# Reordering TensorE in two cross attentions and six local attention layers of one long kernel

## The chip, the cores and the metric

The kernel runs on one core of one Trainium2 chip. The metric is the device time of one execution in microseconds, the median of three runs. The profile is of one execution, by the hardware profiler.

## What is computed

Eight sub-layers run one after the other on `x` [4, 256, 128], each added to `x`; four of them attend to a context `ctx` [4, 1601, 128]. All is float32. Cut to what the change touches:

```python
# L0: 16 heads of 64, key and value = ctx
q = einsum('nkm,hmd->nhkd', layernorm(x), Wq) + bq      # k, v alike from ctx
scores = where(mask, -1e9, q @ k^T / sqrt(64));  y = softmax(scores) @ v;  concat(y) @ Wo + bo
# L1 ffn: six layers of local attention (window 32, 16 heads of 64) and a gated ffn
x = attn_layer(shift_tokens(x), ...) + x;  x = ffn_layer(shift_tokens(x), ...) + x
#   attn_layer: q, k, v = x @ Wqkv; l2norm, scales, rotary on q and k;
#   softmax(8 * q @ k^T over the window's own and the previous 32 keys) @ v; @ Wo
# L2: 16 heads of 8, key and value = ctx
scores = q @ k^T / sqrt(8);  out = softmax(scores) @ v;  out @ Wo^T + bo
```

The other sub-layers (mixtures of experts, two further cross attentions, a quantised ffn) are not touched.

## The kernel before

Each engine has a program of its own, written out by hand in one order; semaphores tie them (`wait_ge`, `then_inc`), and a wait holds everything behind it on that engine. SyncE issues most DMAs.

**First cross attention** (`l0x_*`). A unit of work is a pair of heads of one sequence (4 x 8 = 32 pairs), in two slots, one for each tile of 128 queries: `slot(j, ...)` with `t = j % 2`, even and odd. TensorE makes scores of the 1601 keys in two halves (L627, into banks 0 to 3); VectorE adds the mask and takes the maximum (`masked`, L726); ScalarE takes the exponential in place (`exps`, L818); VectorE divides by the sum (`normal`, L739 and L741). A slot later TensorE transposes these probabilities in seven groups (L649), ScalarE and VectorE copy even and odd groups from PSUM (L833, L756), and the output product (L665) takes the copies. The values of a pair (L612, copies L825 and L749) and the keys and queries of the next pair (L599, L595; copies L812 and L718) lie between. Values and transposes share banks 4 and 5 by turns, bank 6 is the output's, bank 7 the queries'.

**Local layers** (`l1f_*`). One layer walks 64 steps, a head of a sequence each, and three more. In step s TensorE makes the scores of two heads (L1938 and L1940, every other step), the value product of head s-3 (`output`, L1960 to L1962), the transposes of the probabilities of head s-2 (`probs_T`, L1948), and then whatever that step holds of the next sequence's projections (L1882, `values` L1891), their transposes (L1903) and the transposes of finished outputs (`out_T`, L1911). Four heads share one bank for their products; VectorE's `divided` (L2166, L2168) empties it by a division, and the first head of the next four waits for that. L2126 is VectorE's rotation, which frees the banks of `values`. L2308 and L2331 are ScalarE's copies of transposes.

**Third cross attention** (`l2x_*`). All engines walk one list, `l2_walk`. Queries and keys are split into three bfloat16 parts; six DMAs for each half of a head pair stack the key parts (L1057, 96 for a sequence). A quad is four heads, in 28 places `r`; TensorE makes scores for the maxima alone (L1198, reduced by L1303), then the exponents again with the maximum subtracted (L1213), and the products (L1228). The row sums are spread over the partitions by one matmul (L1235), VectorE takes the reciprocal (L1318), and GpSimd multiplies (L1114). L1143 is the key projection, L1167 a folding of the queries, L1182 (`shifted`) their form with the maximum, which GpSimd prepares (L1102 to L1108); L1083 to L1092 are GpSimd's key split for the later sequences.

## Time and profile before

| | us |
|---|---|
| median of three runs (lowest, highest) | 4290.24 (4286.84, 4306.9) |
| profiled execution, its span | 4292.0, 4290.2 |
| first cross attention | 56 to 1037 |
| six local layers | 1391 to 3200 |
| third cross attention | 3200 to about 3690 |
| mean granted TensorE clock over the span | 0.874 |

A row of the page or of a view names the engine, the line of the kernel, the operation, what it writes and reads, and a count. PE is TensorE's matmuls, PEld its weight loads, DVE VectorE, ACT ScalarE, POOL GpSimd, SP SyncE (SPq its DMA issue). A bracket at the end holds the idle time before the instruction and what ended it. The granted clock is a share of 2.4 GHz: 1.00 and 0.50 are its two levels.

### The profile page before, as it was taken

The page shows a single profiled execution, that of the slowest core. Times are in us where ns is not written, and L with a number is a line of the kernel's source. Part 1 is how long each engine was busy: PE and PEld are TensorE (multiplying, and loading weights), DVE is VectorE, ACT ScalarE, POOL GpSimd, SP SyncE. Part 2 cuts the span into 40 slices and gives each one's busy share as a digit, 9 for nine tenths or more (in the row PEclk, how much of TensorE's full clock was granted, in tenths as well). Part 3 has the DMA queues.
Part 4 walks back from the last instruction along what each step waited for, and adds up shares of the span by engine and source line. Part 5 has one row for each costly group of instructions (what it writes and reads, how often), then busy time and mean ns, then how long its engine had stood idle before and what let it go on. Part 6 is the DMA issues. An engine that isn't in the chain of part 4 may idle for free.

```text
span 4290.2 us, 60935 instructions
## 1 busy us (share of the span) xinstructions
PE 3394.5 (79%) x19739; PEld 2151.9 (50%) x19739; DVE 2234.3 (52%) x5449; ACT 2088.6 (49%) x4289; POOL 633.2 (15%) x423
## 2 busy tenths in 40 slices
PE   6888888888766688787787887887867898468888
PEld 4555555555444356455554564554643333136665
DVE  3656666564233554564554555646525776643332
ACT  3444444443344355555564564555543666234433
POOL 1000000000000331331322313314211220000000
PEclk8999999999977788898898898899876998578878
DMA  1000000000000000000000000000001110000000
GB/s 56 12 6 7 9 7 9 8 6 8 27 16 8 26 1 16 12 16 6 7 16 12 1 16 12 1 20 8 1 8 30 28 29 10 5 25 2 2 0 25
DMA packets 41555, 55.08 MB, mean 13 GB/s; under 512 B 6652, under 2 KB 34952, under 8 KB 40424
## 3 DMA queue, kind: packets, MB, share of 16 engines
q1 hardware_dynamic: 41320, 52.16, 4.7%
q8 instruction: 121, 1.98, 0.2%
q14 instruction: 114, 0.93, 0.1%
HBM read 41.47 MB, written 0.52 MB: 10 GB/s over the span
## 4 chain that ended last, share of the span: by engine, by line
PE 37%; DVE 12%; ACT 8%; issue 8%; SPq 1%; POOL 0%; DVEq 0%; ACTq 0%; DMA 0%; POOLq 0%
PE psum L1882 4%; PE psum L283 3%; PE psum L1228 2%; PE psum L263 2%; PE psum L1960 2%; PE psum L1948 2%; PE psum L1924 2%; DVE shared L2126 2%; PE psum L1891 2%; PE psum L1938 2%; ACT shared L2322 2%; PE psum L1198 1%; SPq L1057 1%; PE psum L1903 1%; PE psum L1962 1%
## 5 line engine op out<-in xcount | busy, mean ns | idle before, releaser
L2156 DVE CUSTOM_DVE_ANT_0 shared<-psum,const 128x128 f32<-128x128 f32 (+1 forms) x768 | 204.1, 303 | 427.1 <-PE psum L1940 421.3
L2322 ACT ACTIVATE shared<-shared 128x128 f32<-128x128 f32 (+1 forms) x768 | 380.0, 498 | 80.9 <-DVE shared L2161 80.5
L1810 POOL TENSOR_TENSOR shared<-shared 128x1024 f32<-128x1024 f32 x96 | 225.8, 2352 | 1133.2 <-DVE shared L2126 751.6
L2331 ACT ACTIVATE shared<-psum 128x384 f32<-128x384 f32 x384 | 187.4, 488 | 380.1 <-PE psum L1948 380.1
L833 ACT ACTIVATE shared<-psum 128x512 f32<-128x512 f32 (+1 forms) x256 | 139.0, 543 | 416.7 <-PE psum L649 416.7
L726 DVE CUSTOM_DVE_ANT_0 shared<-psum,shared 128x1024 f32<-128x1024 f32 (+1 forms) x256 | 243.7, 989 | 143.0 <-PE psum L627 143.0
L1960 PE MATMUL psum<-shared 128*128 128x64 f32 x768 | 173.7, 311 | 173.4 <-DVE shared L2168 116.5
L649 PE MATMUL psum<-ident,shared 128*128 128x128 f32 (+1 forms) x1664 | 245.5, 284 | 79.0 <-DVE shared L756 45.9
L1303 DVE TENSOR_REDUCE shared<-psum 128x1 f32<-128x1024 f32 (+1 forms) x256 | 243.3, 983 | 89.4 <-PE psum L1198 85.3
L1882 PE MATMUL psum<-shared 128*128 128x512 f32 x384 | 253.0, 796 | 43.8 <-DVE shared L2126 37.6
L1371 ACT ACTIVATE shared<-psum 128x512 f32<-128x512 f32 (+1 forms) x448 | 230.2, 568 | 104.7 <-PE psum L1213 102.4
L1960 PEld LDWEIGHTS psum<-shared 128*128 128x128 f32 x768 | 130.5, 208 | 276.7 <-DVE shared L2168 117.2
L649 PEld LDWEIGHTS psum<-ident,shared 128*128 128x128 f32 (+1 forms) x1664 | 180.8, 143 | 129.2 <-DVE shared L756 68.0
L627 PE MATMUL psum<-shared 64*128 64x512 f32 (+1 forms) x1024 | 216.6, 528 | 8.4 <-issue 4.5
L756 DVE COPY shared<-psum 128x512 f32<-128x512 f32 x192 | 132.9, 692 | 168.7 <-PE psum L649 168.6
L1948 PE MATMUL psum<-ident,shared 128*128 128x128 f32 x1152 | 215.2, 301 | 0.0
L818 ACT ACTIVATE shared<-shared 128x1601 f32<-128x1601 f32 x128 | 207.0, 1618 | 2.6 <-DVE shared L734 2.6
L2123 DVE TENSOR_TENSOR shared<-psum,shared 128x1024 f32<-128x1024 f32 x96 | 117.6, 1225 | 169.5 <-ACT shared L2298 163.2
L2308 ACT ACTIVATE shared<-psum 128x512 f32<-128x512 f32 x288 | 169.4, 588 | 74.8 <-PE psum L1903 45.2
L665 PE MATMUL psum<-shared 128*64 128x256 f32 (+1 forms) x1664 | 193.6, 382 | 0.0
L1903 PE MATMUL psum<-ident,shared 128*128 128x128 f32 x768 | 124.7, 287 | 69.8 <-ACT shared L2308 53.1
L1962 PE MATMUL psum<-shared 128*128 128x64 f32 x768 | 164.1, 299 | 0.0
(318 smaller groups left out, 7214.4 us busy)
## 6 DMA issues: line engine op xcount, KB each, us to landing
shared<-shared SPq DMA_DIRECT2D x384, 25.0 KB
shared<-in_lqkv SPq DMA_DIRECT2D x6, 1536.0 KB, 6.4
shared<-in_w SPq DMA_DIRECT2D x32, 193.0 KB, 2.4
shared<-in_mask_i SPq DMA_DIRECT2D x4, 800.5 KB, 4.0
shared<-in_ctx SPq DMA_DIRECT2D x4, 768.0 KB
shared<-in_lwo SPq DMA_DIRECT2D x6, 512.0 KB, 4.3
...
```

Source lines behind the costliest of these rows:

```text
L627: out = pe.matmul(k.bank(2 * a + i)[:, 0:m], k.a_qT[r, par, t * P:(t + 1) * P], k.a_kT[r, par, c0 + i * HALF:c0 + i * HALF + m], start=Tru ...
L649: out = pe.transpose(k.bank(4 + g % 2)[0:w, j * P:(j + 1) * P], k.a_p[:, p, a, t * P:t * P + w], k.ident[:])
L726: dve.tensor_tensor_reduce(k.a_p[:, t, a, c0:c0 + w], k.psum[:, 2 * a:2 * a + 2, :].rearrange("p b c -> p (b c)")[:, 0:w], k.a_fillm[:, t, ...
L818: act.activation(k.a_p[:, t, a, 0:C], k.a_p[:, t, a, 0:C], ACT.Exp, bias=k.a_nmax[:, t, a:a + 1], accum_out=k.a_sum[:, t, a:a + 1]).then_i ...
L1303: dve.tensor_reduce(k.b_part_max[:, pair % 2, at:at + 1], k.psum[:, 2 * a:2 * a + 2, :].rearrange("p b c -> p (b c)")[:, 0:w], AX.X, ALU.max)\
L1371: act.activation(k.b_pT[0:w, slot % 3, h, 0:m * S], l2_bank(k, "exps", G, r)[0:w, 0:m * S], ACT.Exp)\
L1810: pool.tensor_tensor(k.qk_tok[:, x], k.rot1[:, x], k.rot2[:, x], ALU.add).then_inc(k.l_added, 1)
L1882: out = pe.matmul(k.bank(5 + c)[:], k.xs_n[:, t * P:(t + 1) * P], k.wqkv[:, w:w + HALF], start=True, stop=True)
L1948: out = pe.transpose(k.bank(2 + h % 2)[:, c * P:(c + 1) * P], k.l_probs[:, h % 4, c * P:(c + 1) * P], k.ident[:])
L1960: pe.matmul(o[:, c:c + LD], k.l_pTs[:, h % 2, 0, :], k.l_vt[:, s, 0, v], start=True, stop=True)
L1962: pe.matmul(o[:, S + c:S + c + LD], k.l_pTs[:, h % 2, 2, :], k.l_vt[:, s, 1, v], start=False, stop=True)\
L2322: out = act.activation(k.l_probs[:, h % 4, o:o + w], k.l_masked[:, h % 4, c:c + w], ACT.Exp, bias=k.l_nmax[:, h % 4, t:t + 1], scale=k.l_r ...
```

## The change

Three places.

*First cross attention*: values and transposes use three banks (4, 5, 7) by turns, and the queries go into the free half of bank 6. ScalarE copies all four value groups, VectorE none. In an even slot TensorE sets each output group between the transposes three groups on; the odd slot holds no output any more but the keys in two parts, with the transposes between, and the queries behind them. VectorE's and ScalarE's slots follow: the exponentials of an odd slot come after the copies of the keys.

*Local layers*: in every step with `step % 4 == 3`, the one whose value product belongs to the first head of four, that product goes to the end of TensorE's step.

*Third cross attention*: the mean of the norm comes ahead of the keys; the keys wait for their own weights alone; the split of the first sequence's keys is GpSimd's, chunk by chunk; the eight folding constants and the ones are made by VectorE; 18 of the 96 first stacking DMAs are issued by ScalarE; scores are set between the exponents on the other 64 rows; the sums are gathered in eight columns, inverted there, spread by eight matmuls into tiles of 32 columns, and VectorE multiplies from PSUM.

The diff, cut to its core:

```diff
+A_BANKS = [4, 5, 7]
+A_ACT, A_DVE = (0, 2, 4, 6), (1, 3, 5)
...
+    def queries(G, par, n, done=None):
+        pe.wait_ge(k.a_q, G + FREE)
+
+        pe.wait_ge(k.a_o, G - 1 + FREE)
+        if done is not None:
+            pe.wait_ge(k.res, RES["l0x"] + 2 + done)
+        pe.matmul(k.bank(6)[:, S:2 * S], k.w0[:, par, 0:P], k.xn[:, seq(n)], start=True, stop=True)\
+          .then_inc(k.a_q_psum, 1)
...
     def values(G, par, s):
...
+            if g < 3:
+                copied(s - 2, (6, 4, 5)[g])
             else:
-                pe.wait_ge(taken, 2 * G + 1 + FREE)
+                pe.wait_ge(k.a_v, NG * G + 1 + FREE)
+            bank = k.bank(A_BANKS[g % 3])
...
-    def output(G, par, s, n, tiles):
-        for t in tiles:
...
+        for g in groups:
+            if g == 0:
                 pe.wait_ge(k.a_o, G + FREE)
+                pe.wait_ge(k.a_v, NG * (G + 1) + FREE)
                 pe.wait_ge(k.res, RES["l0x"] + 1 + n)
...
+            copied(s, g)
+            t0, m = A_GROUPS[g]
+            for t in range(t0, t0 + m):
+                w = min(P, C - t * P)
+                for a in range(2):
+                    r = slice(a * L0_D, (a + 1) * L0_D)
+                    out = pe.matmul(k.bank(6)[r, 0:S], k.a_v_tok[0:w, par, t, r], k.a_pT[0:w, t, a, :],
+                                    start=(t == 0), stop=(t == KT - 1))
+            if g == len(A_GROUPS) - 1:
                 out.then_inc(k.a_pv, 1)
...
             scores(G, par, s, t, 0)
         if t == 0:
+
             if new:
                 values(G, par, s)
                 scores(G, par, s, t, 1)
             if back:
-                transposes(s - 1, 1, range(len(A_GROUPS)), G if new else None)
-            if pv:
-                output(G - 1, 1 - par, s - 1, n, range(A_SPLIT))
+                of = G if new else None
+                transposes(s - 1, 1, (0, 1, 2), of)
+                for g in range(len(A_GROUPS)):
+                    output(G - 1, 1 - par, s - 1, n, (g,))
+                    if g + 3 < len(A_GROUPS):
+                        transposes(s - 1, 1, (g + 3,), of)
             return
-        if pv:
-            output(G - 1, 1 - par, s - 2, n, range(A_SPLIT, KT))
+        if back:
+            transposes(s - 1, 0, (0, 1, 2))
         if new:
             scores(G, par, s, t, 1)
         if edge and j == 5:
             projected(n)
+        if following and edge and j == 3:
+            pe.wait_ge(k.a_ctx_ready, n + 2)
         if back:
-            transposes(s - 1, 0, range(4))
+            transposes(s - 1, 0, (3, 4))
         if following:
-            if edge and j == 3:
-                pe.wait_ge(k.a_ctx_ready, n + 2)
-            keys(G + 1, 1 - par, s + 1, n + 1 if edge else n)
+            keys(G + 1, 1 - par, s + 1, n, (0, 1))
         if back:
-            transposes(s - 1, 0, range(4, len(A_GROUPS)))
+            transposes(s - 1, 0, (5,))
+        if following:
+            keys(G + 1, 1 - par, s + 1, n, (2, 3))
+            queries(G + 1, 1 - par, n + 1 if edge else n, n if edge and j == 5 else None)
+        if back:
+            transposes(s - 1, 0, (6,))
 
     pe.wait_ge(k.a_ctx_ready, 1)
-    keys(0, 0, 0, 0)
+    keys(0, 0, 0, 0, range(NC))
+    queries(0, 0, 0)
     l0_slots(pe, slot)
...
+            if back:
+                normal(s - 1, 1, 1)
             if new:
-                values_odd(G, par)
                 masked(s, t, 1)
                 largest(s, t)
             if back:
-                copies(s - 1, 1, (1, 3, 5))
+                copies(s - 1, 1, (1, 3))
             if new:
                 normal(s, t, 0)
+            if back:
+                copies(s - 1, 1, (5,))
+            if new:
+                normal(s, t, 1)
             return
         if pv:
             out(G - 1, pair + (j // 2 - 1))
+        if back:
+            copies(s - 1, 0, (1,))
         if new:
             masked(s, t, 1)
...
+            copies(s - 1, 0, (3, 5))
         if following:
             queries(G + 1, 1 - par)
-        if back:
-            copies(s - 1, 0, (5,))
         if new:
             normal(s, t, 0)
...
         act.activation(k.a_p[:, t, a, 0:C], k.a_p[:, t, a, 0:C], ACT.Exp, bias=k.a_nmax[:, t, a:a + 1],
                        accum_out=k.a_sum[:, t, a:a + 1]).then_inc(k.a_exp, 1)
 
-    def values_even(G, par):
-        for g in (0, 2):
-            t0, m = GROUPS[g]
+    def values(G, par):
+        for g, (t0, m) in enumerate(GROUPS):
...
-                           ACT.Copy).then_inc(k.a_v_even, 1)
+            act.activation(k.a_v_tok[0:w, par, t0:t0 + m, :],
+                           k.bank(A_BANKS[g % 3])[0:w, 0:m * P].rearrange("p (t d) -> p t d", t=m),
+                           ACT.Copy).then_inc(k.a_v, 1)
...
     def slot(j, Q, n, pair, new=True, back=True, pv=True, following=True, edge=False):
         s, G, t, par = 2 * Q + j, Q + j // 2, j % 2, j // 2 % 2
         if t == 0:
             if new:
-                values_even(G, par)
+                values(G, par)
             if back:
-                copies(s - 1, 1, (0, 2, 4, 6))
+                copies(s - 1, 1, (0, 2))
             if new:
                 exps(s, t, 0)
+            if back:
+                copies(s - 1, 1, (4,))
+            if new:
                 exps(s, t, 1)
+            if back:
+                copies(s - 1, 1, (6,))
             return
         if back:
-            copies(s - 1, 0, (0, 2))
-        if new:
-            exps(s, t, 0)
+            copies(s - 1, 0, (0, 2, 4))
         if following:
             keys(G + 1, 1 - par)
         if back:
-            copies(s - 1, 0, (4, 6))
...
+L2_SHARED = 3
+L2_SCORES = (0, 1, 4, 5, 6, 9, 10, 13, 14, 15, 18, 19, 20, 23, 24, 27)
...
+    take("mean")
     for c in range(3):
         take("keys", 0, c)
-    take("norm")
+    take("var")
     take("keys", 0, 3)
+    for c in range(NC):
+        take("key_parts", 0, c)
     take("queries", 0)
     take("queries", 1)
-    take("split")
+    take("query_parts", 0)
     take("fold", 0)
     take("fold", 1)
+    take("loads")
     take("bias")
+    take("query_parts", 1)
     for i in range(L2_AHEAD):
         scores(i)
...
-            for i in range(16):
-                if i * L2_SLOTS // 16 == r:
-                    scores(16 * (G + 1) + L2_AHEAD + i)
+            if r in L2_SCORES:
+                scores(l2_scores_at(G, r))
             if 0 <= G < L2_QUADS:
                 take("exps", G, r)
             if r % 4 == 0:
...
                     take("products", slot // len(L2_GROUPS), slot % len(L2_GROUPS))
             if r == 6 and G >= 1:
                 take("summed", G - 1)
-            if r == 11 and G >= 1:
+            if r == 10 and G >= 1:
+                take("sums", G - 1)
+            if r == 15 and G >= 1:
                 take("spread", G - 1)
-            if r == 16 and G >= 4 and G % 4 == 0:
+            if r == 19 and G >= 4 and G % 4 == 0:
                 take("y", G // 4 - 1)
...
+    sp.dma_start(k.b_const[:], k.d.const2).then_inc(k.x_ld, 16)
+    sp.dma_start(k.b_wo[:], k.d.w2o).then_inc(k.x_ld, 16)
...
-        sp.wait_ge(k.b_key_parts, 1 if n == 0 else 1 + n * NC)
+        sp.wait_ge(k.b_key_parts, (n + 1) * NC)
...
-            for a in range(2):
+            for a in range(1 if n == 0 and p < L2_SHARED else 2):
...
-    pool.wait_ge(k.w2x_ld, 48)
-    for p in range(L2_PAIRS):
-        pool.tensor_scalar(k.b_fold[:, p, :], k.b_const[:, 0:PM2], k.b_const[:, PM2 + p:PM2 + p + 1], None,
-                           ALU.mult).then_inc(k.b_set, 1)
-        if p == 1:
-            pool.memset(k.b_v[:], 1.0).then_inc(k.b_set, 1)
-    pool.wait_ge(k.b_set, L2_SET["all"])
+    pool.wait_ge(k.b_set, 4)
...
-    def divided(G):
-        if G % 4 == 0 and G:
-            pool.wait_ge(k.b_full, l2_place("y", G // 4 - 1) + 1)
-        pool.wait_ge(k.b_dve, l2_taken("spread", G))
-        pool.tensor_tensor(k.b_on[:, G % 4, :], k.b_o[:, G % 2, :], k.b_inv[:, G % 2, :], ALU.mult).then_inc(k.b_on_ready, 1)
-
...
     def exps(G, r):
         g, h = divmod(r, 4)
...
+        t0, m = L2_GROUPS[g]
+        i = l2_scores_at(G, r) if r in L2_SCORES else 16 * L2_QUADS
+        beside = i < 16 * L2_QUADS
+        if beside:
+            scores_wait(i)
         bank = ring("exps", G, r)
...
+        for b in range(2):
+
+            if beside:
+                scores_part(i, b)
+            if b < m:
+                exps_part(G, r, bank, t0 + b)
 
...
+    def sums(G):
+
+        bank = ring("sums", G)
+        pe.wait_ge(k.b_o_ready, G + 1)
+        for t in range(2):
+            out = pe.matmul(bank[:, 4 * t:4 * t + 4], k.b_o[:, G % 2, t * P:(t + 1) * P], k.b_const[:, SEL2:SEL2 + 4],
+                            start=True, stop=True)
+        out.then_inc(k.b_full, 1)
+
     def spread(G):
         bank = ring("spread", G)
-        pe.wait_ge(k.b_o_ready, G + 1)
-        pe.matmul(bank[:, 0:S], k.b_const[:, SEL2:SEL2 + P], k.b_o[:, G % 2, :], start=True, stop=True).then_inc(k.b_full, 1)
+        pe.wait_ge(k.b_dve, l2_taken("sums", G))
+        for t in range(2):
+            for i in range(4):
+                out = pe.matmul(bank[32 * i:32 * i + 32, t * P:(t + 1) * P],
+                                k.b_inv[:, G % 2, 4 * t + i:4 * t + i + 1].to_broadcast([P, 32]), k.ident[:],
+                                start=True, stop=True)
+        out.then_inc(k.b_full, 1)
...
+    def mean():
...
+        for p in range(L2_PAIRS):
+            dve.tensor_scalar(k.b_fold[:, p, :], k.b_const[:, 0:PM2], k.b_const[:, PM2 + p:PM2 + p + 1], None,
+                              ALU.mult).then_inc(k.b_folds, 1)
+        dve.memset(k.b_v[:], 1.0).then_inc(k.b_folds, 1)
+
...
+    def sums(G):
+        dve.wait_ge(k.b_full, l2_place("sums", G) + 1)
+        dve.reciprocal(k.b_inv[:, G % 2, :], l2_bank(k, "sums", G)[:, 0:8]).then_inc(k.b_dve, 1)
+
     def spread(G):
+        if G % 4 == 0 and G:
+            dve.wait_ge(k.b_full, l2_place("y", G // 4 - 1) + 1)
         dve.wait_ge(k.b_full, l2_place("spread", G) + 1)
-        if G >= 2:
-            dve.wait_ge(k.b_on_ready, G - 1)
...
+            act.wait_ge(k.b_key_parts, n * NC)
...
+    def loads():
+
+        act.wait_ge(k.b_key_parts, NC)
+        for p in range(L2_SHARED):
+            if p >= 2:
+                act.wait_ge(k.b_kst_ld[p % 2], l2_loaded(0, p) - L2_LOADS)
+            for block, (part, _) in enumerate(STACK):
+                to, frm = 64 + block * L2_D, (2 * p + 1) * L2_D
+                act.dma_start(k.b_kst[to:to + L2_D, 0, p, :], k.b_kp[frm:frm + L2_D, part, :])\
+                   .then_inc(k.b_kst_ld[p % 2], 16)
...
                 scores(n, h)
-            if step >= 3:
+
+            if step >= 3 and step % 4 != 3:
...
                     hidden_out(0)
+            if step % 4 == 3:
+                output(*divmod(step - 3, LH))
         out_T(NB - 1, 0, 0)
```

## Rows read from the trace of the kernel before

**Rows 1.** the page's first line and busy time, share and instructions of each engine

```profile
span 4290.2 us, 60935 instructions
PE 3394.5 (79%) x19739; PEld 2151.9 (50%) x19739; DVE 2234.3 (52%) x5449; ACT 2088.6 (49%) x4289; POOL 633.2 (15%) x423
```

**Rows 2.** windows: stretch, its length, engines' busy time, TensorE clock, DMA share, GB/s

```profile
56.00:1037.00 981.00, 852.10 (x5545) 550.50 (x5546) 588.90 (x1218) 435.74 (x639) 30.12 (x9) 1.00 0.03 8
1745.00:2030.00 285.00, 223.04 (x1213) 152.74 (x1211) 155.87 (x471) 160.22 (x411) 79.17 (x31) 0.86 0.04 11
```

**Rows 3.** timeline (start, us, engine, line, operation, [idle, releaser]), first stage, one pair

```profile
261.42 2.19 PE L627 MATMUL psum<-shared 64*128 64x512 f32 x8 [0.17 <-issue]
...
263.59 1.22 DVE L726 CUSTOM_DVE_ANT_0 shared<-psum,shared 128x1024 f32<-128x1024 f32 x1 [1.32 <-PE psum L627]
...
269.38 1.09 PE L649 MATMUL psum<-ident,shared 128*128 128x128 f32 x8
...
270.73 0.66 PE L649 MATMUL psum<-ident,shared 128*128 128x128 f32 x4 [0.25 <-ACT shared L833]
...
287.17 0.47 DVE L718 TENSOR_SCALAR shared<-psum,shared 128x256 f32<-128x256 f32 x1
...
291.16 0.43 PE L649 MATMUL psum<-ident,shared 128*65 128x128 f32 x2 [0.44 <-ACT shared L833]
291.53 2.07 PE L627 MATMUL psum<-shared 64*128 64x512 f32 x8
```

**Rows 4.** groups by line and shape, 120 to 963: busy, mean ns, idle before

```profile
L649 PE MATMUL psum<-ident,shared 128*128 128x128 f32 x1335 | 192.9, 281 | 55.2 <-DVE shared L756 41.1 <-ACT shared L833 14.1
...
L612 PE MATMUL psum<-shared 128*65 128x128 f32 x54 | 11.7, 298 | 35.6 <-DVE shared L749 35.6
```

**Rows 5.** groups by line, local layers, 1391 to 3170

```profile
L1960 PE MATMUL psum<-shared 128*128 128x64 f32 x768 | 173.7, 311 | 173.4 <-DVE shared L2168 116.5 <-ACT shared L2331 54.4
```

**Rows 6.** timeline, a local layer, value products behind the division

```profile
2125.13 0.43 PE L1960 MATMUL psum<-shared 128*128 128x64 f32 x2 [2.71 <-DVE shared L2168]
...
2150.45 1.29 DVE L2126 TENSOR_TENSOR shared<-psum,shared 128x512 f32<-128x512 f32 x2
...
2151.88 0.69 DVE L2168 TENSOR_TENSOR shared<-psum,shared 128x512 f32<-128x512 f32 x1
...
2152.63 0.43 PE L1960 MATMUL psum<-shared 128*128 128x64 f32 x2 [1.55 <-DVE shared L2168]
...
2153.35 0.49 PE L1948 MATMUL psum<-ident,shared 128*128 128x128 f32 x3
2153.68 3.51 PE L1891 MATMUL psum<-shared 128*128 128x512 f32 x4
...
2169.39 0.44 PE L1960 MATMUL psum<-shared 128*128 128x64 f32 x2 [1.39 <-DVE shared L2168]
...
2172.72 0.49 PE L1938 MATMUL psum<-shared 64*128 64x128 f32 x4 [1.68 <-ACT shared L2308]
```

**Rows 7.** windows, a local layer and the last stage, columns as in rows 2

```profile
2154.00:2156.00 2.00, 2.00 (x3) 0.68 (x2) 1.57 (x3) 1.39 (x5) 0.56 (x2) 0.50 0.00 0
...
3984.00:3986.00 2.00, 2.00 (x12) 2.00 (x10) 0.12 (x1) 1.43 (x4) 0.00 (x0) 0.50 0.00 0
```

**Rows 8.** timeline, start of the third cross attention

```profile
3203.27 5.42 PE L1143 MATMUL psum<-ctxT,w2x 128*128 128x512 f32 x6 [5.56 <-DMA shared<-in_w2o]
...
3227.91 17.44 SPq L1057 DMA_DIRECT2D shared<-shared  x26
...
3237.71 1.04 PE L1198 MATMUL psum<-shared 48*128 48x512 bf16 x4 [6.93 <-DMA shared<-shared]
...
3302.22 0.40 PE L1182 MATMUL psum<-shared 128*128 128x128 bf16 x2 [6.75 <-POOL shared L1108]
```

**Rows 9.** instructions of one line: shortest/median/longest ns, first and last start

```profile
L1318 DVE RECIPROCAL shared<-psum x16: 1757/1758/1758, 3319.9 to 3671.2; 128x256 f32<-128x256 f32 x16
...
L2161 DVE SCALAR_TENSOR_TENSOR shared<-shared x384: 160/163/2062, 1460.4 to 3152.4; 128x2 f32<-128x2 f32 x192
```

247 lines of the change are left out of this document (127 added, 120 removed).

## The prediction

> **What bounds the kernel now.** I read the busy line first, then the windows by stage, the groups by line in two stages, and last the timeline of one stretch of each. The busy line has TensorE at 3394.5 of 4290.2 us [rows 1]. No engine is full, so what counts in each stage is the wait that TensorE meets in its own order; the three edits all reorder TensorE.
>
> The first cross attention runs at the full granted clock, with TensorE busy 852.10 of 981.00 us; VectorE has 588.90 and ScalarE 435.74, so neither is a limit [rows 2]. One head pair (two slots) lasts from 261.42 to 291.53, 30.11 us, and there are 32 [rows 3]. The waits in it are all of one sort: two PSUM banks are filled by turns, and TensorE waits until a copy has emptied one. Over 28 pairs the full transposes waited 55.2 us and the last value tile 35.6 [rows 4], 1.97 and 1.27 a pair; the last transposes add .44 [rows 3], so 3.7 a pair. A wait costs more than its idle: four transposes behind a wait take .66 us, eight in a row 1.09 [rows 3], so each start pays about .66 - .43 = .23, taken as .2. The pair whose rows I read has seven waits (the first and the last on transposes stand there, at 270.73 and 291.16): 3.7 + 7 x .2 = **5.1 us a pair**. Without them a pair would be 25.0.
>
> In the six local attention layers the dearest group is the value product: 173.4 us of idle, 116.5 of it behind VectorE's division L2168 [rows 5], 19.4 a layer. The product of the first head of a group of four needs the bank that the division of the group before empties. The granted clock is .86 there [rows 2], and it drops after such waits: the product waits 1.55 and starts at 2152.63, and from 2154 to 2156 the clock is .50 [rows 6, 7].
>
> The third cross attention starts late (first scores at 3237.71, after 6.93 of waiting for the copies of the keys [rows 8]), stalls once for 6.75 us [rows 8], and then runs one quad of heads each (3671.2 - 3319.9) / 15 = 23.4 us, by the first and last of its 16 reciprocals [rows 9].
>
> **The change part by part.** *First cross attention.* A third bank joins the ring, and score, value, key and output matmuls are set between transposes. At most this gives back all 5.1 us of a pair. What becomes late instead, by my reading of the new order:
> - scores of the second half in an odd slot were behind 28 output matmuls; now they are behind three groups of transposes, 12 x .136 = 1.6 us by the eight in 1.09, while VectorE needs 1.22 for each of two masked copies [rows 3]: 2 x 1.22 - 1.6, about .75 us late.
> - the projection of the queries now comes last but one group, so the next scores wait for its copy, .47 [rows 3]: .5 us.
> - ScalarE's exponentials of an odd slot move behind its copies of the keys, so VectorE stands at their normalisation with the next masked copy queued behind it: .45 us, and the keys of the other half wait .25 for a bank.
> - output (half-width tiles) and transposes (full tiles) now alternate: 11 more switches of shape a pair. The one row that shows such a switch has .17 us of idle [rows 3]; others show none. I take .1: 1.1 us.
>
> ScalarE gets two more copies of 512 columns a pair and VectorE loses them; with 435.74 of 981 us busy that is hidden, and costs nothing while ScalarE's copies stand ahead of its exponentials, as they do. New waits and switches: .75 + .5 + .45 + .25 + 1.1 = 3.05. Net 5.1 - 3.05, about 2.05 us, x 32 = **-66 us**. The ends: nothing new appears, 32 x 5.1 = -163; all old waits return elsewhere and the switches stay, 32 x 1.1 = +35. I stay near the middle because a reordering keeps each chain of producer and consumer, only under other cover.
>
> On the switches a rule stands against this edit: the Trainium skill, TensorEngine Tiling (Array Packing), section Key Properties, says that changing the tiling mode drains TensorE. The .17 row agrees in kind. If every switch cost that row, the edit would lose .8 us a pair more, 25 us in all.
>
> *Local layers.* The product of every fourth step moves behind the transposes of the probabilities and whatever else the step holds. What covers the wait decides, and that differs by step. In the third of the four (2152.63) the step still holds three transposes (.33, from 2153.35 to 2153.68) and a value projection; but the rotation that frees the projection's banks (L2126) ends only .14 before the division begins (2150.45 + 1.29 to 2151.88), so some .35 of waiting stays and 1.2 of 1.55 are hidden [rows 6]. In the fourth (2169.39) the key transposes come forward, and with them the copy that the next scores wait 1.68 for [rows 6]; of its 1.39 I take three quarters, 1.07, since the wait differs between the sequences. In the first (2125.13, 2.71 of wait) and the second there is only the transposes' .33. A layer: 3 x 1.2 + 3 x 1.07 + 6 x .35 + .3 (the last sequence has one short wait, partly hidden) = 9.2; six layers, 55 us. The clock: four 512-column matmuls at .50 take 3.51 us [rows 6, 7] and would take half at the full clock; if two of these falls a layer go, 2 x 1.75 x 6 = 21. Together **-75 us**. No instruction is added; VectorE and ScalarE run the same queues, and the moved product must only be done when the copy two heads on fills its buffer, one step later. The ends: 0, if TensorE waits for the same division a little later, and 116.5 + 3 x 21 = -180.
>
> *Third cross attention.* Four things. (a) The keys need only their weights, not the constants, whose last load held TensorE for 5.56 us [rows 8]; the split of the first keys moves to GpSimd by chunk, and half of the first three pairs' copies moves to ScalarE's queue. SyncE issues these copies at 17.44 / 26 = .67 us each from 3227.91 [rows 8]; twelve fill a pair, so six from each queue save 4 us, and the split ends earlier. First scores 10 us earlier; ends 0 and 14. (b) GpSimd's wait for all 96 copies (64 us of issue) ends some 20 us earlier with 18 fewer issues on SyncE and the earlier start; the stall of 6.75 [rows 8] goes. (c) The reciprocal of 256 columns (1.76 us [rows 9]) becomes one of 8 columns and a product read from PSUM, about 1.2 less on VectorE, against eight matmuls of 128 columns on TensorE in place of one of 256: at .11 each (three in .33 [rows 6]) +.4 to +.8. (d) Scores alternate with exponential products on the other half of the rows. (c) and (d) I put at -1.0 us a quad, 16 us; ends -1.76, the whole reciprocal on the path, and +.8, the matmuls alone on it. Sum 10 + 7 + 16 = **-33 us**, ends -49 (14, 7 and 16 x 1.76) and +6 (the start gives nothing, 16 x .8, less the 7 of the stall).
>
> The folding constants (8 operations) move from GpSimd to VectorE, at the time GpSimd splits the keys. A two-column VectorE operation in the layers takes .163 us in the median and 2.062 at worst [rows 9]. The Trainium skill, Advanced Engine Details and Errata, section VectorE Performance Modes, says that VectorE's second port is shared with GpSimd and the two block each other. By that rule eight operations could lose 8 x 1.9 = 15 us, more than the 10 of (a), and the forecast would be 10 us later.
>
> **The sum.** -66 - 75 - 33 = -174 from the profiled 4292.0 (span 4290.2 [rows 1] and 1.8 around it): 4118. The median of the runs is 1.8 below the profiled time: **4116 us**.
>
> **The rivals.**
> - *Handed on*: in the first cross attention the new waits and switches eat the 5.1 us, and in the layers only the direct 55 us come, because the clock falls at other idle places (another 54.4 us of those products' idle is behind ScalarE [rows 5]). For it: every copy is still on its chain. 4290 - 0 - 55 - 33 = 4202 us.
> - *All of it*: three banks are enough, no new wait appears and only the switches stay (32 x (5.1 - 1.1) = -128), and the whole 116.5 goes: 4290 - 128 - 116 - 33 = 4013 us. Against it: the steps with only .33 us of cover.
> - *Slower, by the clock of the first cross attention*: its seven waits a pair keep TensorE below continuous work now, and it holds the full clock [rows 2]. Packed, it may lose it: in the last stage the clock stands at .50 from 3984 to 3986 in a stretch where TensorE is never idle [rows 7]. At a mean of .75 a pair takes 25.0 / .75 + 1.95 = 35.3 us, 5.2 more than now, +165; less the 108 of the other two parts this is +57: 4347 us. It decides below .79. Against it: 981 us at 1.00 with 87% busy.
> - *No effect*: the order changes and the same chains end last, 4285 us. Against it: the rows show cover for at least the third and fourth steps.
>
> **How the numbers follow.** Forecast .60, handed on .18, all of it .12, slower by the clock .05, no effect .05. The likeliest gives 4116. The range reaches from about the middle of the scatter of all of it, 4020, to handed on with half the full price of the switches above it, 4215; it leaves out some .06 below and .10 above with what lies past handed on. A measurement tells about .5% (21 us) from no change. Faster by more: .60 + .18 + .12 = .90; within: .05; slower: .05.
>
> **What would show it.** The first stage should last about 915 us in place of 981 at a clock of 1.00, the waits on L756 and L749 nearly gone, new ones at the scores (on the masked copy and the queries). In the layers the product's wait for the division should fall from 116.5 to some 50 us, and the clock rise above .86. In the third cross attention the first scores should follow the first key product by some 24 us in place of 34.4 (3203.27 to 3237.71 [rows 8]), and the 6.75 us stall be gone. Wrong would be: a clock under .95 in the first stage, a new wait of over 1 us a slot there, or an unchanged idle sum of the value products.

## The result, and the profile after

The changed kernel has a median of 4125.53 us (4114.40 to 4135.82) against 4293.83 for the kernel before, measured beside it: a ratio of 0.9604, with a 95% interval of 0.9566 to 0.9643. The prediction was 4116 us. The profiled execution went from 4292.0 to 4135.82 us, which is the slowest of the four after the change: the two profiles differ by 156 us, the medians by 168.

The page of the changed kernel, its first line and the engines' busy time, answers to [rows 1]:

```profile
span 4134.0 us, 61789 instructions
PE 3360.2 (81%) x20027; PEld 2141.6 (52%) x20027; DVE 2214.0 (54%) x5410; ACT 2119.7 (51%) x4353; POOL 623.3 (15%) x414
```

TensorE has 288 more matmuls and is busy 34 us less, so some ran faster. I cut both traces at the same events: the first stage whole; the layers from their first scores to their last value product; the third cross attention from there to its last output projection, its last 428 to 440 us (from the first scores on) also alone. Windows of the kernel before, columns as in [rows 2]: layers, then third cross attention from its first scores.

```profile
1458.20:3159.30 1701.10, 1348.44 (x7253) 918.62 (x7253) 936.17 (x2823) 967.46 (x2469) 481.80 (x184) 0.87 0.03 9
3237.70:3677.70 440.00, 387.63 (x3450) 162.16 (x3450) 284.33 (x324) 257.09 (x538) 72.20 (x192) 0.87 0.14 23
```

The same of the changed kernel, with its first stage ahead:

```profile
56.90:968.20 911.30, 884.27 (x5542) 555.02 (x5542) 563.91 (x1154) 465.56 (x702) 31.58 (x9) 0.99 0.03 8
1390.70:3023.00 1632.30, 1303.05 (x7253) 904.96 (x7253) 953.21 (x2823) 968.85 (x2469) 481.65 (x184) 0.89 0.03 9
3090.70:3518.70 428.00, 365.27 (x3738) 158.50 (x3738) 266.08 (x341) 259.59 (x540) 60.40 (x176) 0.91 0.14 23
```

| stage, us | before | after | difference | predicted |
|---|---|---|---|---|
| first cross attention | 979.7 | 911.3 | -68 | -66 |
| layers | 1701.1 | 1632.3 | -69 | -75 |
| third cross attention, from the layers' end | 518.3 | 495.6 | -23 | -33 |

**First cross attention.** A pair now lasts from 334.36 to 362.36, 28.00 us in place of 30.11 [rows 3]. Timeline of TensorE in the changed kernel (start, us, line, [idle, releaser]); L643 are the scores, L663 the transposes, L679 the output, L599 the keys:

```profile
253.59 1.53 PE L663 MATMUL psum<-ident,shared 128*128 128x128 f32 x12
255.05 1.08 PE L679 MATMUL psum<-shared 128*64 128x256 f32 x8
256.07 0.66 PE L663 MATMUL psum<-ident,shared 128*128 128x128 f32 x4
...
263.55 1.99 PE L643 MATMUL psum<-shared 64*128 64x512 f32 x8
...
267.01 2.44 PE L643 MATMUL psum<-shared 64*128 64x512 f32 x8
...
270.31 1.99 PE L599 MATMUL psum<-shared 128*128 128x512 f32 x4
...
272.57 1.20 PE L599 MATMUL psum<-shared 128*128 128x512 f32 x4
...
334.36 2.09 PE L643 MATMUL psum<-shared 64*128 64x512 f32 x8 [0.44 <-DVE shared L742]
...
362.36 2.19 PE L643 MATMUL psum<-shared 64*128 64x512 f32 x8 [0.57 <-DVE shared L742]
```

The waits of [rows 4] are gone. In their place the second-half scores of an odd slot take 2.44 us (without a delay by the mask 1.30, as experiment e7 shows), the keys come in two pieces, 1.99 and 1.20, and the first scores wait about half a microsecond for the queries' copy (L742). From 253.59 to 263.55 transposes and output alternate, with nine changes of tile shape between them where the kernel before has one.

**Layers.** The list of TensorE's waits over the layers (line, what was waited for: us in total, times, longest), kernel before. L1960 is the product, L1903 the transposes, L1938 the scores:

```profile
PE psum L1960 <- DVE shared L2168: 116.5, 72, 2.7
...
PE psum L1903 <- ACT shared L2308: 49.0, 61, 3.0
PE psum L1938 <- ACT shared L2308: 31.0, 20, 1.7
...
PE psum L1903 <- DVE shared L2145: 14.7, 12, 2.2
```

and of the changed kernel, where L2069 is the product, L2012 the transposes, and L2020 are the transposes of finished outputs:

```profile
PE psum L2012 <- ACT shared L2420: 73.1, 81, 3.0
...
PE psum L2069 <- DVE shared L2280: 36.9, 17, 2.4
PE psum L2012 <- DVE shared L2257: 36.9, 18, 2.5
...
PE psum L2020 <- ACT shared L2420: 24.6, 22, 1.4
```

The wait for the division fell by 79.6 us, from 72 times to 17. But the transposes' two waits grew from 63.7 to 110.0: TensorE reaches the next ring earlier and waits there. Length less busy time in the windows above is what counts: idle fell from 352.7 to 329.3, only 23 us. The other 45 of the 69 are the same 7253 matmuls taking less time, at a granted clock of .89 in place of .87.

**Third cross attention.** Its first scores come 24.6 us after the first key projection (3066.03 to 3090.67), as forecast, but they are not what follows next. Timeline of the changed kernel, ScalarE, TensorE and VectorE, at the start of the stage:

```profile
3083.89 13.71 ACTq L1450 DMA_DIRECT2D shared<-shared  x18
...
3097.65 0.63 ACT L1438 ACTIVATE shared<-shared 128x512 bf16<-128x512 f32 x1 [13.38 <-DMA shared<-shared]
...
3090.67 1.04 PE L1240 MATMUL psum<-shared 48*128 48x512 bf16 x4 [6.38 <-DMA shared<-shared]
...
3101.59 0.66 PE L1240 MATMUL psum<-shared 48*128 48x512 bf16 x2 [9.88 <-DVE shared L1389]
...
3098.32 0.69 DVE L1342 TENSOR_TENSOR shared<-shared 128x512 f32<-128x512 f32 x1 [13.05 <-ACT shared L1438]
...
3100.32 3.86 DVE L1389 TENSOR_REDUCE shared<-psum 128x1 f32<-128x1024 f32 x4
```

The 18 stacking DMAs hold ScalarE's queue for 13.71 us. Behind them stands its half of the second split of the queries (L1438), for this VectorE waits 13.05 us, and behind that on VectorE stands the maximum of the first scores (L1389), which TensorE awaits for 9.88. So 10 us were won at the scores and most of them lost one step further on.

### The profile page after: what moved, and what is told of

Same layout as the page of the kernel before. It is cut to its first block, busy times and chain, and to the rows that moved or that the text cites. A ratio compares the mean times of both kernels' runs of the same rounds, so it can differ in the third digit from the quotient of the medians.

```text
span 4134.0 us, 61789 instructions
## 1 busy us (share of the span) xinstructions
PE 3360.2 (81%) x20027; PEld 2141.6 (52%) x20027; DVE 2214.0 (54%) x5410; ACT 2119.7 (51%) x4353; POOL 623.3 (15%) x414
## 4 chain that ended last, share of the span: by engine, by line
PE 37%; DVE 12%; ACT 10%; issue 8%; POOL 1%; ACTq 0%; SPq 0%; DVEq 0%; DMA 0%; POOLq 0%
PE psum L1991 3%; PE psum L283 3%; PE psum L1292 3%; PE psum L263 2%; ACT shared L2434 2%; PE psum L2033 2%; PE psum L2069 2%; PE psum L2057 2%; ACT shared L2420 2%; DVE shared L2238 2%; PE psum L2012 2%; PE psum L1240 2%; PE psum L2047 2%; PE psum L2071 1%; PE psum L2000 1%
## 5 line engine op out<-in xcount | busy, mean ns | idle before, releaser
L1389 DVE TENSOR_REDUCE shared<-psum 128x1 f32<-128x1024 f32 (+1 forms) x256 | 243.5, 986 | 104.7 <-PE psum L1240 101.1
L1991 PE MATMUL psum<-shared 128*128 128x512 f32 x384 | 233.0, 739 | 43.7 <-DVE shared L2238 37.5
L643 PE MATMUL psum<-shared 64*128 64x512 f32 (+1 forms) x1024 | 252.0, 532 | 18.7 <-DVE shared L742 16.2
L663 PE MATMUL psum<-ident,shared 128*128 128x128 f32 (+1 forms) x1664 | 243.5, 282 | 8.6 <-DVE shared L765 7.7
L663 PEld LDWEIGHTS psum<-ident,shared 128*128 128x128 f32 (+1 forms) x1664 | 184.0, 142 | 106.9 <-issue 41.4
L2069 PE MATMUL psum<-shared 128*128 128x64 f32 x768 | 165.3, 300 | 89.6 <-ACT shared L2443 51.2
L2012 PE MATMUL psum<-ident,shared 128*128 128x128 f32 x768 | 128.9, 293 | 116.0 <-ACT shared L2420 77.2
L679 PE MATMUL psum<-shared 128*64 128x256 f32 (+1 forms) x1664 | 215.3, 389 | 0.0
L2069 PEld LDWEIGHTS psum<-shared 128*128 128x128 f32 x768 | 126.4, 204 | 157.0 <-ACT shared L2443 76.3
L2012 PEld LDWEIGHTS psum<-ident,shared 128*128 128x128 f32 x768 | 91.8, 149 | 177.6 <-issue 85.5
```

Source lines behind the costliest of these rows:

```text
L643: out = pe.matmul(k.bank(2 * a + i)[:, 0:m], k.a_qT[r, par, t * P:(t + 1) * P], k.a_kT[r, par, c0 + i * HALF:c0 + i * HALF + m], start=Tru ...
L663: out = pe.transpose(k.bank(A_BANKS[g % 3])[0:w, j * P:(j + 1) * P], k.a_p[:, p, a, t * P:t * P + w], k.ident[:])
L1389: dve.tensor_reduce(k.b_part_max[:, pair % 2, at:at + 1], k.psum[:, 2 * a:2 * a + 2, :].rearrange("p b c -> p (b c)")[:, 0:w], AX.X, ALU.max)\
L1991: out = pe.matmul(k.bank(5 + c)[:], k.xs_n[:, t * P:(t + 1) * P], k.wqkv[:, w:w + HALF], start=True, stop=True)
L2012: out = pe.transpose(k.bank(7)[:, c * P:(c + 1) * P], k.qk_tok[:, x, (4 * g + c) * P:(4 * g + c + 1) * P], k.ident[:])
L2069: pe.matmul(o[:, c:c + LD], k.l_pTs[:, h % 2, 0, :], k.l_vt[:, s, 0, v], start=True, stop=True)
```

## The experiments

Each ratio is to the kernel before, run beside it, with its 95% interval.

**The parts alone.** The kernel before with the hunks of one of the three places only.

```diff
# e1: A_BANKS, l0x_* only    # e2: the moved output() only    # e3: l2x_*, l2_walk only
+A_BANKS = [4, 5, 7]
...
-            if step >= 3:
+            if step >= 3 and step % 4 != 3:
...
+L2_SHARED = 3
```

> Only the first cross attention has the new order; the local layers and the third cross attention are as before. Theory (the three parts add up, as the stages of the two traces suggest): its stage, first scores to last addition of the value bias, falls from 980 to about 911 us, the total by 66 to 70 us, and the two other stages keep their length within 5 us. Rival (the parts interact, for instance over the clock of what follows): the total moves by less than 50 us, or a later stage by more than 10.

> Only the moved value product of the local layers. Theory A (the waits): the total falls by 65 to 72 us, and the idle ahead of TensorE's matmuls in the layers by as much. Theory B (mostly the clock, as the trace of the changed kernel suggests): the total falls by the same 65 to 72, but the idle sum of TensorE in the layers by only about 25, and the busy time of the same 7253 matmuls by about 45.

> Only the third cross attention is changed. Theory (three parts add up): the total falls by about 22 us, all of it between the end of the layers and the end of this stage. Rival: more, up to 33, if the earlier stages' changes cost it something.

Measured: 0.9873 (0.9830 to 0.9915), 0.9855 (0.9814 to 0.9895), 0.9928 (0.9902 to 0.9954). The three gains, 1.27, 1.45 and .72%, sum to 3.44% against 3.96% together, a difference that the intervals leave open. In us they are 55 (37 to 73), 62 (45 to 80) and 31 (20 to 42). The first stage of e1 lasts 911.3 us as expected, but its whole gains less than the 66 to 70 expected. In the layers of e2 the idle falls by 29 us and the busy time by 25, so the idle is near theory B's 25 and the clock's part smaller than its 45. e3 gains more than the 22 of its theory, as its rival said. Windows of the layers in e1 (old layers), and of the layers and the third cross attention in e2 (new layers, old cross attention):

```profile
1390.20:3081.20 1691.00, 1339.04 (x7253) 917.55 (x7254) 942.62 (x2823) 968.47 (x2469) 481.54 (x184) 0.87 0.03 9
```

```profile
1461.10:3108.40 1647.30, 1323.74 (x7253) 920.68 (x7254) 952.98 (x2823) 963.33 (x2469) 481.70 (x184) 0.88 0.03 9
3184.60:3604.70 420.10, 366.18 (x3450) 156.17 (x3450) 283.75 (x324) 256.40 (x538) 71.88 (x192) 0.92 0.14 24
```

Two things follow. Unchanged layers last 1689 to 1703 us in four kernels (before, e1, e3, e11), changed ones 1615 to 1647 in eight (after, e2, e4, e6 to e9, e12): the layers gain 42 to 88, whichever two are set side by side, and the scatter is that of the clock: TensorE idles 352 to 353 us in the four and 319 to 329 in the eight, so waits are some 23 to 35 us of the gain in any pair, while the busy time of the same matmuls runs from 1337 to 1350 and from 1291 to 1324. And the *old* third cross attention takes 420.1 us at a clock of .92 in e2, against 440.0 at .87 in the kernel before: 20 us of that stage come and go with the clock, in the same code.

**What in the first cross attention pays.** e6 keeps the third bank but sets all transposes ahead of all outputs in the even slot; e7 keeps the interleaving and gives the odd slot two output groups as cover for the mask, and its keys in one piece.

```diff
# e6
-                for g in range(len(A_GROUPS)): ...
+                transposes(s - 1, 1, range(len(A_GROUPS)), of)
+                output(G - 1, 1 - par, s - 1, n, range(len(A_GROUPS)))
# e7
-                for g in range(len(A_GROUPS)):
+                for g in range(5):
...
+        if pv:
+            output(G - 1, 1 - par, s - 2, n, (5, 6))
         if new:
             scores(G, par, s, t, 1)
...
+            transposes(s - 1, 0, (3, 4, 5))
...
+            keys(G + 1, 1 - par, s + 1, n, (0, 1, 2, 3))
```

> The changed kernel, but in the even slots of the first cross attention all seven groups of transposes come first and then all output groups, with three banks as in the change. It tells the third bank from the alternation. If the third bank gives nearly all: the stage lasts 905 to 920 us (911 in the change), as the waits for copies that come back are outweighed by ten fewer switches a pair (10 x .115 x 32 = 37 us). If the alternation is needed: the transposes wait for copies again (ScalarE's copy of group 4 stands behind an exponential of 1.6 us), 1.5 us or more a pair, and the stage lasts 950 to 970 us.

> The changed kernel with the last two output groups of a pair moved into its odd slot, behind the first three groups of transposes, and the sixth group of transposes ahead of the keys. Theory (in the changed kernel the second half of the odd slot's scores is 1.1 us late behind VectorE's masked copy, and the keys .8 late behind the next): both waits shrink, and the stage falls from 911 to 870 to 890 us. Rival (VectorE's own chain of masks, normalisations and copies paces the pair by now): the waits move to the next scores or to the transposes, and the stage stays within 5 us of 911.

Measured: e6 0.9558 (0.9507 to 0.9610), first stage 898.0 us; e7 0.9519 (0.9469 to 0.9568), first stage 873.1. Timeline of TensorE in e6, columns as above:

```profile
249.86 2.01 PE L663 MATMUL psum<-ident,shared 128*128 128x128 f32 x16
...
252.45 1.31 PE L663 MATMUL psum<-ident,shared 128*128 128x128 f32 x10 [0.58 <-DVE shared L769]
253.69 5.84 PE L679 MATMUL psum<-shared 128*64 128x256 f32 x52
259.46 1.99 PE L643 MATMUL psum<-shared 64*128 64x512 f32 x8
```

e6 makes eight fewer changes of tile shape a pair, gets one wait of .58 back, and its stage is 13.3 us *shorter* than that of the changed kernel, and shorter than either theory had it: the interleaving of the even slot costs more than it hides. What pays is the rest of the edit, the third bank with the copies that moved to ScalarE and the new odd slot; no run separates these. The price of a change of shape: one more transpose in a row takes (1.53 - .66) / 8 = .109 us and one more output (5.84 - 1.08) / 44 = .108, so 26 and 52 of them need 8.45 us. The block lasts 263.55 - 253.59 = 9.96 us interleaved, 1.51 more, with ten changes counting the last one to the scores: .15 us each. Here it lasts 259.46 - 249.86 = 9.60, of which two changes are .3, and the rest, .85, is the price of the one wait, .58 of idle and the restart behind it. Eight changes at .15 are 1.2 us, more than the .85 that they hide. The TensorE timeline of e7 at the odd slot:

```profile
256.25 1.52 PE L679 MATMUL psum<-shared 128*64 128x256 f32 x12
257.70 1.30 PE L643 MATMUL psum<-shared 64*128 64x512 f32 x8
...
260.30 2.92 PE L599 MATMUL psum<-shared 128*128 128x512 f32 x8
```

Twelve output matmuls ahead of the second-half scores cover the mask: 1.30 us in place of 2.44. The mask's 1.14 by 32 pairs are 36.5 of the 38 us that the stage is shorter than that of the changed kernel, as its theory expected. The keys in one piece gain about .1: from the first to what follows the last they take 263.06 - 260.30 = 2.76 us, and 3.29 - .44 = 2.85 in the changed kernel (270.31 to 273.60, less four transposes). There they alternate with transposes of the same tile shape, twice for that .1, so the .15 goes with the change of shape and not with the alternation as such.

**Is it the wait or the clock, in the layers?** e5 is the kernel before with eight transposes of the identity into an unused quarter of a bank, ahead of the waiting product of every fourth step (13 places a layer). No wait is taken away; only TensorE's idle is filled.

```diff
+            if step % 4 == 3 and (n < NB - 1 or h == 3):
+                pe.wait_ge(k.l_pT, i * (NB * LH) + (step - 3) + 1 + FREE)
+                for _ in range(8):
+                    pe.transpose(k.bank(2)[:, 3 * P:4 * P], k.ident[:], k.ident[:])
             if step >= 3:
```

> The kernel before, with the value product where it was, and eight transposes of the identity into an unused quarter of a bank (their result is not used) ahead of each of the 72 waits for the division, as soon as the copy of that head is done. No wait is shortened; TensorE only works in place of part of the idle. Theory (two thirds of the layers' gain is the granted clock, which idle stretches of one to three microseconds lower): the busy time of the other 7253 matmuls in the layers falls by 20 us or more from 1348, the granted clock rises above .87, and the layers get 10 to 40 us shorter than 1701. Rival (the gain is the hidden waits): the layers keep 1690 to 1705 us or get longer by the added work.

Measured: 0.9948 (0.9917 to 0.9979), 9 to 36 us of the whole; layers 1667.6 us, 21 to 35 under the four kernels with the same order. The window of the layers in e5:

```profile
1459.10:3126.70 1667.60, 1364.25 (x7878) 952.55 (x7878) 947.32 (x2823) 969.40 (x2469) 482.00 (x184) 0.90 0.03 9
```

Two groups of e5 by line (count | busy us, mean ns | idle before); the second is the added work:

```profile
L1882 PE MATMUL psum<-shared 128*128 128x512 f32 x368 | 217.1, 721 | 31.6 <-DVE shared L2130 31.4
...
L2014 PE MATMUL psum<-ident 128*128 128x128 f32 x624 | 88.6, 287 | 16.3 <-ACT shared L2335 10.5
```

and the first of these groups in the kernel before:

```profile
L1882 PE MATMUL psum<-shared 128*128 128x512 f32 x368 | 238.6, 784 | 30.6 <-DVE shared L2126 30.4
```

With 624 useless matmuls added, the stage is shorter: the same 368 projections take 721 ns each in place of 784, at a clock of .90 in place of .87. All the other matmuls together are busy 1364.25 - 88.6 = 1275.7 us in place of 1348.44. In these layers an idle TensorE costs a second time, through the clock of what follows.

**The start of the third cross attention.** e4 is the changed kernel with the second split of the queries taken later, behind the first maxima. e8 is e4 with GpSimd's split of the next sequence's keys also moved to the end of its 28 places, and e11 does this last alone to the kernel before.

```diff
# e4 and e8
-    take("query_parts", 1)
     for i in range(L2_AHEAD):
...
+            if G == -1 and r == 20:
+                take("query_parts", 1)
# e8 and e11
-                if r in (9, 12, 22, 25):
-                    take("key_parts", G // 4 + 1, (9, 12, 22, 25).index(r))
+                if r in (20, 22, 24, 26):
+                    take("key_parts", G // 4 + 1, (20, 22, 24, 26).index(r))
```

> The changed kernel with one step of the third cross attention later: the split of the second half of the queries, which is not needed before the third sequence, comes at place 20 of the first round and no longer ahead of the first scores. Theory (VectorE's first reduction is held by that split, which waits for ScalarE behind its 18 DMA issues): the first reduction comes about 8 us earlier after the first scores (1 us in place of 9.6), and the whole is 6 to 9 us faster than the changed kernel, 4117 to 4120. Rival (the copies of the keys pace the start anyway): the first reduction comes earlier but later pairs wait for their copies, and the time stays at 4125.

> As the run with the late split of the queries, and GpSimd's key split of the later sequences moved from places 9, 12, 22, 25 to 20, 22, 24, 26 of its round, behind the small steps that the shifted queries wait for. Theory (what the earlier start gave was handed on to GpSimd, which stands at the end of the 96 stacking DMAs with those steps behind it, 5.2 us): that wait of TensorE is gone, the third cross attention lasts about 488 us from the end of the layers in place of 493.8, and the whole 4110 to 4114. Rival: another wait takes its place, 4118.

> The kernel before, with one edit: GpSimd's key split of the later sequences of the third cross attention at places 20, 22, 24, 26 of its round in place of 9, 12, 22, 25. Theory (what the third cross attention gained in the change is its one stall of 6.8 us and the half clock behind it, not the reciprocal, the alternation or the start): the stall goes, the granted clock of the stage rises from .87 to about .91, and the stage with its start falls from 518 to 490 to 500 us. Rival (the other edits bring the gain): 508 to 518 us.

Measured: e4 0.9582 (0.9548 to 0.9615), stage 493.8 us; e8 0.9580 (0.9530 to 0.9631), stage 490.5; e11 1.0004 (0.9978 to 1.0030), stage 525.1. Timeline of e4, TensorE and GpSimd:

```profile
3082.28 0.66 PE L1241 MATMUL psum<-shared 48*128 48x512 bf16 x2 [1.29 <-DVE shared L1390]
...
3128.51 0.61 POOL L1113 CAST shared<-shared 128x512 bf16<-128x512 f32 x1 [16.41 <-DMA shared<-shared]
...
3136.90 0.40 PE L1222 MATMUL psum<-shared 128*128 128x128 bf16 x2 [5.21 <-POOL shared L1138]
```

The wait of 9.88 becomes 1.29, which confirms what held VectorE: the first maximum comes 68.4 us behind the layers' end in place of 77.3. But GpSimd then arrives earlier at its key split, stands 16.41 us for the last stacking DMAs, and the stall of [rows 8] is back with 5.21. Moving that split as well (e8) takes the stall away. The first reciprocal, a place that every version passes, comes 141.5 us behind the layers' end in the changed kernel, 137.1 in e4 and 130.1 in e8. The length of the stage doesn't show these gains: e6 and e7, whose code for it is the changed kernel's own, take 490.4 and 493.8 us and the changed kernel 495.6, so the 493.8 of e4 and the 490.5 of e8 are within the scatter, and the intervals of the whole overlap too.

In e11 the stall is gone from the old code as well, and the time is unchanged. Windows from the first maximum to the first reciprocal, and from there to the last, of the kernel before, the changed kernel and e11:

```profile
3238.80:3319.90 81.10, 66.08 (x368) 26.47 (x369) 46.22 (x56) 25.85 (x54) 15.43 (x36) 0.62 0.20 32
3319.90:3671.20 351.30, 316.76 (x3071) 133.02 (x3069) 236.31 (x268) 231.24 (x484) 56.04 (x155) 0.93 0.13 21
```

```profile
3100.30:3164.50 64.20, 55.70 (x369) 23.14 (x369) 45.50 (x57) 25.16 (x53) 15.44 (x36) 0.74 0.18 29
3164.50:3512.90 348.40, 303.73 (x3342) 132.10 (x3341) 218.68 (x284) 233.16 (x486) 44.97 (x140) 0.96 0.13 22
```

```profile
3242.90:3311.20 68.30, 59.47 (x368) 24.06 (x369) 46.02 (x55) 25.87 (x54) 15.45 (x36) 0.70 0.19 31
3311.20:3682.10 370.90, 337.99 (x3072) 137.64 (x3071) 236.61 (x267) 232.49 (x485) 55.79 (x155) 0.87 0.13 21
```

Up to the first reciprocal, removing the stall in e11 does win its idle and the clock with it: 12.8 us, of which 6.2 are idle and 6.6 the same 368 matmuls at .70 in place of .62. Behind it e11 loses 19.6 us again, at a clock of .87 in place of .93. So the theory, that the whole stage gets shorter by the stall and the clock, falls. Why the clock is lower there, the runs leave open.

**The alternation of scores and exponents.** e12 is the changed kernel with both score parts issued ahead of the exponents of a place.

```diff
-        for b in range(2):
-
-            if beside:
-                scores_part(i, b)
-            if b < m:
-                exps_part(G, r, bank, t0 + b)
+        if beside:
+            scores_part(i, 0)
+            scores_part(i, 1)
+        for b in range(m):
+            exps_part(G, r, bank, t0 + b)
```

> The changed kernel, with the alternation of the third cross attention undone: at each place both parts of the scores come first and then the exponents, as in the kernel before, at the same places. In the five runs with the old code of that stage it lasted 496 to 525 us at a granted clock of .84 to .92, in the eight with the new code 488 to 496 at .90 to .92. Theory (the alternation keeps TensorE's work dense on both halves of its rows, and with it the clock): the stage with its start lasts 505 us or more, its clock is under .89. Rival (the alternation does nothing, and the clock gain comes from the other edits, the reciprocal or the start): 490 to 497 us at .90 to .92.

Measured: 0.9607 (0.9576 to 0.9638), against 0.9604 with it; the stage took 500.5 us at .89, between the two theories. The four-quad stretches, from one reciprocal to the fourth after it, where the clock was full, settle more. Windows of the kernel before, of the changed one, and of e12:

```profile
3415.56:3511.26 95.70, 86.31 (x867) 38.00 (x867) 70.99 (x81) 64.85 (x136) 20.91 (x52) 1.00 0.16 27
```

```profile
3268.58:3365.47 96.89, 84.36 (x939) 37.63 (x938) 66.20 (x86) 65.37 (x137) 17.95 (x48) 1.00 0.16 27
```

```profile
3161.41:3258.35 96.94, 84.41 (x939) 37.82 (x938) 66.19 (x86) 65.28 (x137) 18.03 (x48) 1.00 0.17 28
```

At the same full clock four quads take 95.70 us before and 96.89 and 96.94 after. The alternation gives .05 us in four quads. What else the edit changes there, the new reciprocal with its eight matmuls and the new places of the scores, gains nothing: VectorE has 5 us less to do, and the stretch is 1.2 us longer.

**A version that beats both.** e9 is e8 with the first cross attention put together anew from e6 and e7: in the even slot the outputs in two blocks of 8 and 32 matmuls, in the odd slot the last 12 as cover, and the queries ahead of the keys, so that their copy is early. e10 adds to e9 the filling of e5 in three steps of each layer.

```diff
# e9
+                transposes(s - 1, 1, (0, 1, 2, 3), of)
+                output(G - 1, 1 - par, s - 1, n, (0,))
+                transposes(s - 1, 1, (4, 5, 6), of)
+                output(G - 1, 1 - par, s - 1, n, (1, 2, 3, 4))
...
             queries(G + 1, 1 - par, n + 1 if edge else n, n if edge and j == 5 else None)
+            keys(G + 1, 1 - par, s + 1, n, (0, 1, 2, 3))
# e10, besides
             if step % 4 == 3:
+                if h in (3,) and (n < NB - 1 or h == 3) and step > 3:
+                    pe.wait_ge(k.l_pT, i * (NB * LH) + (step - 3) + 1 + FREE)
+                    for _ in range(8):
+                        pe.transpose(k.bank(2)[:, 3 * P:4 * P], k.ident[:], k.ident[:])
```

> Built on the run with the late key split. First cross attention: in an even slot four groups of transposes, the first output group, the other three groups, output groups 1 to 4; in an odd slot output groups 5 and 6 behind the first three groups of transposes, then the queries ahead of the keys, the last two groups of transposes behind them. Theory (two things are left in the stage: the switches of shape, about .115 us each, and the next scores' wait for the queries, .5 us): with some eight switches fewer a pair (29 us) and that wait gone (21 us) the stage falls from the 873 of the run with the split output to 820 to 850 us, the whole to 4030 to 4060. Rival (another chain, ScalarE's copies of the keys or VectorE's masks, takes the place): 860 to 880.

> As the run before it, and in the local layers eight transposes of the identity (their result is not used) ahead of the moved product in the first step of four, where the trace of the changed kernel still shows 36.9 us of waiting for the division in 17 places. Theory (an idle stretch of two microseconds costs a stretch at half clock behind it): the layers get 8 to 20 us shorter than in the run without. Rival (the clock falls for other reasons by now): within 5 us of it.

Measured: e9 4053.58 us, 0.9436 (0.9407 to 0.9465); e10 4027.59 us, 0.9366 (0.9335 to 0.9396), which is .9366 / .9604 = .975 of the changed kernel. Windows of e9, first stage and layers, and of e10, layers:

```profile
56.80:904.60 847.80, 834.82 (x5542) 564.95 (x5542) 563.90 (x1154) 450.00 (x702) 30.10 (x9) 0.99 0.03 9
1325.90:2941.00 1615.10, 1291.01 (x7253) 895.81 (x7254) 952.69 (x2823) 964.16 (x2469) 481.63 (x184) 0.90 0.03 10
```

```profile
1327.00:2934.00 1607.00, 1272.55 (x7398) 886.83 (x7398) 953.80 (x2823) 963.02 (x2469) 481.71 (x184) 0.92 0.03 10
```

e9's first stage has TensorE busy 834.82 of 847.80 us: little idle is left there. Its length is in the range expected; what the fewer changes and the earlier queries each give was not separated. e10 is 26 us faster than e9 by the medians, and the intervals lie apart. Its layers are busy 18 us less with 144 matmuls more, and 8 us shorter, the lower end of what was expected. The two profiled executions, of 4043.70 and 4033.71 us, show only 10 of the 26.

## Why the prediction was right or wrong

**First cross attention, forecast -66, measured -68: the sum held and its terms did not.** The old waits did go, all of them. Of what was to come up in their place, the term that was too small is the masked copy: 2.44 - 1.30 = 1.14 us, not .75. Its own working, 2 x 1.22 - 1.6, gives .84, and it let the copy begin with the end of the first scores, where the trace has it begin at 265.72, .25 after TensorE has gone on to the transposes. The 1.14 in each odd slot is also the sign of being wrong that the prediction named, a new wait of over 1 us a slot, if slots are taken one by one; over both slots of a pair it is not reached. The queries cost .44 to .57, as forecast at .5; the keys in two pieces cost .1 and not .25; the .45 at the normalisation did not show. The changes of tile shape were counted as eleven more and are eight, at .15 in place of .1. With the forecast's 25.0 for a pair without waits that makes 25.0 + 1.14 + .5 + .1 + 1.2 = 27.94, against 28.00 measured and 28.05 forecast: too little for the mask and too much for the normalisation and the keys came out even, which is luck. The Trainium skill (TensorEngine Tiling (Array Packing), section Key Properties) says that a change of the tiling mode drains TensorE; the trace agrees in kind, with .15 us a change. It decides the design of this edit: with eight changes fewer a pair and one wait more, e6 is the shorter.

**Layers, forecast -75, measured -69: the sum held, its split did not.** The wait for the division was to fall from 116.5 to some 50 and fell to 36.9. The step that failed is that the direct part would be 55: I costed the cover of the moved product and, for the step behind it, only the one copy that the next scores await, and did not follow TensorE to the next ring. The transposes of finished outputs and of the projections wait 63 us more than before (73.1 + 36.9 + 24.6 in place of 49.0 + 14.7 + 8.3), the scores 17 less (13.7 in place of 31.0), and 23 us of idle are what is left. The clock's part was put at 21 and came out at 45 by these two traces, 25 by e2. That the two misses nearly cancel is luck. e5 shows that it is a cause and no by-product: filling the idle, with no wait made shorter, brought 21 us and more of the layers by itself.

**Third cross attention, forecast -33, measured -23, and more than half of these by the clock.** Three steps, two of them missed.
- *The start, 10 us.* The scores came as early as forecast. I counted ScalarE's 18 issues as time saved on SyncE and did not ask what stands behind them on ScalarE; half of the queries' split does. The first maximum came 2 us earlier than before, counted from the end of the layers (3238.75 - 3159.3 = 79.5 and 3100.32 - 3023.0 = 77.3). e4 shows the cause; that cause removed, the stall of the next step comes back.
- *The stall, 7 us.* It went, since everything ahead of it was later while the DMAs were not.
- *The steady state, 1.0 us a quad.* At equal clock it is .3 us worse a quad; this is the step that failed by most, with 16 us forecast and none found. The reciprocal was put on the path half-way, but the releasers show that TensorE was not waiting for it: in the trace before only GpSimd's multiplication did. Its cost of 1.76 was beside TensorE's work.
- *What came instead.* Nearly all of the gain stands ahead of the first reciprocal, which is 19 us closer to the layers' end than before (3319.9 - 3159.3 = 160.6 and 3164.5 - 3023.0 = 141.5). 2 of them are the start; in the stretch from the first maximum, above, 6.5 are idle, the stall, and 10.4 are the same 368 matmuls at a clock of .74 in place of .62. Behind it the new code takes 348.4 us at .96 and the old 351.3 at .93. The other traces agree: up to the first reciprocal 130 to 142 us in the nine with the new code or a variant of it, and 154 to 161 in the four with the old that keep the stall; behind it 348 to 355 and 351. One is apart: under e2 the old code takes 336.1 us behind the first reciprocal, at .98, and with it the stage takes 496.3, .7 more than the new code. So the edit is worth some 13 us or more at the start of this stage, nothing behind it, and the clock can hide as much; e3, with it alone, is .72% faster as a whole (.46 to .98), 20 to 42 us, which leaves room for the 23 of these profiles and for the 33 of the forecast.

**The rule on VectorE's second port**, which would have cost 10 us: by the Trainium skill (Advanced Engine Details and Errata, section VectorE Performance Modes) VectorE and GpSimd can block each other. The folding constants on VectorE, durations as in [rows 9]:

```profile
L1355 DVE TENSOR_SCALAR shared<-shared x8: 411/414/1249, 3066.8 to 3070.3; 128x384 bf16<-128x384 f32 x8
```

Five of the eight take .41 us; the three that run beside GpSimd's first casts and subtractions take .77, 1.25 and .76, 1.5 us more in all. The normalisation right behind them (L1362) takes .62 and 1.64, and GpSimd's key split of this sequence, on which the stacking DMAs wait, takes 2.2 us longer than that of each later one (L1121 1.96 against 1.16, L1112 1.07 against .61 at worst). So the trace agrees in kind: about 2 us on the path to the first scores, and nothing like 15.

**The rivals.** *Handed on* was wrong for the first stage, which kept 2.1 of its 5.1 us a pair, and had the layers the wrong way round: it let the direct 55 us come and not the clock's part, while it was the waits that were handed on and the clock that gained. *All of it* failed on the mask and the queries: their cover had moved away. *Slower by the clock of the first cross attention* did not occur: the stage holds .99 at 97% busy, and e9 .99 at 98%. *No effect* is excluded by the interval.
